# A gated attention and block-quantised feed-forward kernel: fewer warm-up matmuls, all transposes on TensorE, new orders of work and of loads

## The chip, the cores and the metric

The kernel runs on the 8 cores of one Trainium2 chip. Every core has its own TensorE (PE, matmuls), VectorE (DVE), ScalarE (ACT), GpSimd (POOL) and SyncE (SP, which here only issues DMAs), a scratchpad SBUF of 128 partitions and an accumulator PSUM of 8 banks. The batch is split over the cores; each core gets 4 of 32 batches and all the weights, and no core talks to another. The metric is the device time of the slowest core in microseconds (us), the median over runs.

## What is computed

```python
def block_quant(v, m_bits, bk):          # blocks of 32 along the last dimension share an exponent
    amax = jnp.max(jnp.abs(vb), axis=-1, keepdims=True)
    e = jnp.floor(jnp.log2(jnp.maximum(amax, tiny)))
    scale = jnp.exp2(e - m_bits)
    q = jnp.round(vb / scale) * scale
...
h = gelu_tanh(einsum('etd,efd->etf', layernorm(x), ctx))          # x, ctx: (32, 256, 512)
x = x + tanh(g_xattn) * einsum('etf,efd->etd', h, ctx)
x = x + tanh(g_ffn) * (block_quant(gelu(block_quant(layernorm(x)) @ block_quant(w_fc).T + b_fc))
                       @ block_quant(w_proj).T + b_proj)          # w_fc: (2048, 512), w_proj: (512, 2048)
```

## The kernel before

A core has 4 batches of 256 tokens, in 8 token tiles m of 128 (two to a batch). First comes the attention-like part, batch by batch. DVE takes the statistics of a tile (`stats1`), POOL makes the inverse deviation (`norm1`), DVE or ACT writes the normalised tile, PE transposes it (`turn("xn", n)`), ACT copies the transposed tiles from PSUM (`copy`). PE multiplies by ctx (`scores(b)`), ACT applies the tanh gelu (`gelu1`), PE multiplies by ctx again (`mix(m)`), DVE adds the gated result to x (`residual1`). ctx is loaded twice, as `cols` and as `rows`.

Then the second norm: DVE's `stats2(b)`, POOL's `norm2(b)` (four small instructions, lines 297 to 303, the last of which counts up `stat2_ready`), ACT's `norm2(b)` (a pair of instructions that wait for `stat2_ready`). For the quantisation DVE takes the maximum of each block and masks its exponent (`round_x`: `x_max`, a reduction at line 759, and `x_powers`). PE transposes a tile of x2n and adds and subtracts a large multiple of its power of two, which rounds it (`turn("xq", n)`, lines 373 to 375), and ACT copies it to bf16. Batch 3 goes another way: DVE rounds it in five instructions (`round_x16`), and SP transposes it by two DMAs (`turn_by_dma`). The weight w_fc is treated as x2n is: ACT takes magnitudes of a loaded piece (`magnitudes_fc(c)`, line 621), DVE the block maxima and powers (`magic_fc(c)`, lines 807 to 817), PE turns and rounds tile by tile (`turn("fc", n)`). For w_proj ACT takes magnitudes of four quarters (`magnitudes_proj(c)`, line 627), DVE makes scales for halves (`proj_scales`, lines 830 to 842), integers (`proj_int(c)`, line 868) and rounded values (`proj_rounded`).

The feed-forward part has two groups g of 512 tokens. `fc(g, t)` is four matmuls for hidden tile t of 16; `gelu(g, t)` on ACT follows (line 588). In group 0 the hidden tiles share two PSUM banks, so fc(0,t) waits for gelu(0,t-2). ACT takes magnitudes of the gelu values (`magnitudes_four`, line 615, and `magnitudes`, line 604) into `habs`, DVE folds them (`hidden_max(g, c)`), makes scales (`hidden_scales(g)`) and rounds (`round_hidden`, lines 930 and 938). `project` and `finish` multiply by w_proj, 64 matmuls in each group; ACT and POOL add the first group's result to the output, DVE the second's (`residual2`).

Nothing schedules this at run time. Each engine executes its list in the order written, and waits on semaphores at the points written. fc(1,0) waits until all transposed tiles are copied (`copied`) and the two DMA transposes have landed. The loads are issued by SP in the written order on one queue. Place in SBUF: `hid` of group 0 (hidden gelu values in fp32) lies over ctx, that of group 1 over fc_raw; `habs`, shared by both groups, lies over act1. Before PE has work it multiplies dummies (`warm`).

The lines on which the timing of the second norm hangs:

```python
pool.wait_ge(mv2_done, MB * (b + 1))
nc.gpsimd.tensor_scalar(rstd2[:, at], mv2[:, at, 1], 1.0, EPS, ALU.mult, ALU.add).then_inc(eps2_done, 1)
nc.gpsimd.tensor_scalar(shift2[:, at], mv2[:, at, 0], -1.0, 0.0, ALU.mult, ALU.add).then_inc(negated2, 1)
...
act.wait_ge(stat2_ready, b + 1)
```

Of the kernel before, what the change touches and what calls it, by code (L numbers as in the profile page):

```python
# [4 lines left out]
P = 128  # L5
# [15 lines left out]
MB = S // P  # L21
# [15 lines left out]
BY_DMA = 3  # L37
# [4 lines left out]
WARM = (20, 36, 8, 20)  # L42
# [9 lines left out]
TURNS = [("xn", 0, 1), ("xn", 1, 1), ("xn", 2, 2), ("xn", 4, 2), ("xn", 6, 2), ("fc", 0, 2), ("xq", 0, 2),  # L52
         ("fc", 2, 2), ("xq", 2, 2), ("fc", 4, 2), ("fc", 6, 2), ("fc", 8, 2), ("fc", 10, 2), ("fc", 12, 2),
         ("fc", 14, 2), ("xq", 4, 2)]
# [11 lines left out]
def gated_block(nc, x_dram, cols_dram, rows_dram, g_xattn, g_ffn, fc_dram, b_fc, proj_dram, b_proj, out_dram):  # L66
    place = {}

    with ExitStack() as stack:
# [11 lines left out]
        def sem(name):  # L81
# [21 lines left out]
        hid = [sb_over("hid0", [P, HT, TOK], F32, "ctx"), sb_over("hid1", [P, HT, TOK], F32, "fc_raw")]  # L103
# [8 lines left out]
        habs = sb_over("habs", [P, RING, HC, TOK], BF16, "act1")  # L112
# [16 lines left out]
        x16 = sb("x16", [P, MB * (B - BY_DMA), D], BF16)  # L129
        xsteps = sb("xsteps", [P, 3, MB * DB], BF16)  # L130
# [32 lines left out]
        xmax_done, xexp_done, xpower_done, xstep_done, xinv_done, xint_done, x16_done, x16_turned = (  # L163
            sem(n) for n in ("xmax_done", "xexp_done", "xpower_done", "xstep_done", "xinv_done", "xint_done", "x16_done",
                             "x16_turned"))
# [42 lines left out]
        def _(sp):  # L208
# [45 lines left out]
            load_cols(2)
            load_fc(2)
            load_rows(2)
            load_proj(0)
            load_proj(1)
            load_proj(2)
            load_cols(3)  # L260
            load_fc(3)
            load_rows(3)
            load_proj(3)
            load_fc_bias()
            load_fc(4)
            load_proj_bias()
            turn_by_dma(3)
# [10 lines left out]
        def _(pool):  # L278
# [55 lines left out]
            norm2(2)  # L334
            bias_times_gate()
            add_bias(0)
            norm2(3)
# [6 lines left out]
        def _(pe):  # L344
# [34 lines left out]
            def scores(b):  # L379

                pe.wait_ge(copied, TURN["xn", MB * (b + 1) - 1] + 1)
                pe.wait_ge(cols_in[b], 16)
                if b >= RING:
                    pe.wait_ge(act1_ready, b - RING + 1)
                for c in range(FT):
                    for k in range(KT):
                        mm = pe.matmul(ps_h[:, b % RING, c * S:(c + 1) * S], cols[:, b, k, c * P:(c + 1) * P],  # L387
                                       xnT[:, b % RING, k, :], start=(k == 0), stop=(k == KT - 1))
                mm.then_inc(s_ready, 1)

            def mix(m):
                b = m // MB
                pe.wait_ge(act1_ready, b + 1)
# [3 lines left out]
                for c in range(FT):  # L397
# [4 lines left out]
            def fc(g, t):  # L402
                if t == 0:
                    pe.wait_ge(copied, TURN["xq", GT - 1] + 1 if g == 0 else len(TURNS))
                    if g == 1:
                        pe.wait_ge(x16_turned, 16 * MB * (B - BY_DMA))
                if g == 0:
                    pe.wait_ge(copied, TURN["fc", t] + 1)
                    if t == 0:
                        pe.wait_ge(act1_ready, B)  # L410
# [63 lines left out]
            mix(0)  # L474
            turn("xn", 2)
            turn("xn", 3)
            mix(1)
# [5 lines left out]
            scores(2)  # L483
            turn("xn", 6)
            turn("xn", 7)
            turn("fc", 0)
            turn("fc", 1)
            mix(4)
            mix(5)
            turn("xq", 0)  # L490
            turn("xq", 1)
# [7 lines left out]
            mix(6)  # L499
            fc(0, 0)  # L500
            mix(7)
            fc(0, 1)
            turn("fc", 6)
            turn("fc", 7)
            fc(0, 2)
# [4 lines left out]
            fc(0, 5)  # L510
            turn("fc", 10)
            turn("fc", 11)
            fc(0, 6)
            fc(0, 7)
            turn("fc", 12)
            turn("fc", 13)
            for n in range(8, 12):
                fc(0, n)
            turn("fc", 14)
            turn("fc", 15)  # L520
            for n in range(12, 16):
                fc(0, n)
            turn("xq", 4)
            turn("xq", 5)
            for n in range(0, 14):
# [22 lines left out]
        def _(act):  # L548
            def copy(kind, n):
# [4 lines left out]
                if kind == "xn":  # L554
                    b, m = n // MB, n % MB
                    if b >= RING and m == 0:
                        act.wait_ge(s_ready, b - RING + 1)
# [11 lines left out]

            def gelu1(b):  # L570
                act.wait_ge(s_ready, b + 1)
                nc.scalar.activation(act1[:, b], ps_h[:, b % RING, :].rearrange("p (c s) -> p c s", c=FT),  # L572
                                     ACT.Gelu_apprx_tanh).then_inc(act1_ready, 1)
# [21 lines left out]
            def magnitudes(g, n):  # L595
# [8 lines left out]
                nc.scalar.activation(habs[:, c % RING, 2 * k:2 * k + 2, :], upper(hid[g][:, t:t + 2, :]),  # L604
                                     ACT.Abs).then_inc(habs_ready, 1)

            def magnitudes_four(g, c):
# [4 lines left out]
                if n == 0:  # L612
                    act.wait_ge(o_ready, MT)
                act.wait_ge(gelu_done, HT * g + HC * (c + 1))
                nc.scalar.activation(habs[:, n % RING], upper(hid[g][:, HC * c:HC * (c + 1), :]), ACT.Abs).then_inc(habs_ready, 2)  # L615
# [27 lines left out]
            gelu1(0)  # L643
            copy("xn", 2)
            magnitudes_fc(0)
            norm1(2)
# [415 lines left out]
```

## Time and profile before

| | us |
|---|---|
| median of 3 runs (125.8 to 126.01) | 126.0 |
| the profiled execution | 126.12 |
| its span, slowest core (core 2) | 124.3 |
| spans of the other cores | 122.6 to 124.1 |
| busy on core 2: PE | 114.4 |
| DVE | 105.2 |
| ACT | 81.8 |
| POOL | 20.3 |

The span is the time from the first to the last instruction on a core; the profiled execution's own time has 1.8 us more around it. Granted clock of TensorE is full on all cores but for the last 2 to 3 us. A busy share is an average over the whole span, in which different things limit different stages, so the stages have to be looked at one by one. All times below count from the span's start, on core 2 where no core is named.

### The profile page before, as it was taken

How to read it: one execution, taken by the hardware profiler on the slowest of the kernel's cores; microseconds unless marked ns; L12 is line 12 of the kernel's file. 1: busy time of each engine (PE TensorE's matmuls, PEld its weight loads, DVE VectorE, ACT ScalarE, POOL GpSimd, SP SyncE). 2: the span in 40 equal slices, each digit the busy share in tenths (PEclk: the TensorE clock that was granted, in tenths of full speed). 3: DMA queues.
4: the chain of work that ended last, by engine and by line, in shares of the span. 5: the costliest groups of instructions: out<-in, count | busy, mean ns of one | idle time of the engine just before them, and what ended most of it. 6: DMA issues, size and time to landing. Idle time of an engine off the chain costs nothing.

```text
span 124.3 us, 1674 instructions; the slowest of 8 cores (122.6 to 124.3 us)
## 1 busy us (share of the span) xinstructions
PE 114.4 (92%) x595; PEld 68.1 (55%) x602; DVE 105.2 (85%) x171; ACT 81.8 (66%) x94; POOL 20.3 (16%) x44
## 2 busy tenths in 40 slices
PE   4999799999999899999996979699999999999990
PEld 4999557758746784466662626244444444444430
DVE  1714358969999999999999999899999999999972
ACT  4421127399997989999999999679999802600000
POOL 2402004701202600077040000000000000820000
PEclk9999999999999999999999999999999999999998
DMA  3799999999999999409909703820000000498034
GB/s 126 181 243 300 291 289 306 336 323 337 344 328 357 336 325 292 110 0 169 171 11 200 131 0 64 264 94 5 0 0 0 0 0 0 53 134 158 1 154 183
DMA packets 7772, 20.56 MB, mean 165 GB/s; under 512 B 1876, under 2 KB 1876, under 8 KB 6868
## 3 DMA queue, kind: packets, MB, share of 16 engines
q1 hardware_dynamic: 6128, 17.31, 44.0%
q0 software_dynamic: 1632, 3.15, 15.5%
q8 instruction: 5, 0.08, 0.3%
q14 instruction: 3, 0.02, 0.0%
q10 hardware_dynamic: 4, 0.00, 0.0%
HBM read 14.95 MB, written 3.15 MB: 146 GB/s over the span
## 4 chain that ended last, share of the span: by engine, by line
PE 33%; ACT 27%; DMA 23%; SPq 13%; issue 2%; DVE 1%; ACTq 0%
DMA fc_raw<-w_fc_dram 23%; PE ps_t L434 11%; ACT hid L588 7%; PE ps_h L418 6%; PE ps_h L434 6%; PE ps_o L434 6%; PE ps_t L418 6%; ACT habs L615 5%; ACT fcT L561 4%; SPq L223 4%; SPq L210 4%; ACT fcT L621 3%; SPq L213 2%; ACT habs L604 2%; ACT projT L627 2%
## 5 line engine op out<-in xcount | busy, mean ns | idle before, releaser
L418 PE MATMUL ps_h<-xqT,fcT 128*128 128x512 bf16 x92 | 22.3, 379 | 3.4 <-ACT hid L588 2.0
L930 DVE TENSOR_TENSOR hq<-hid,hinv 128x1024 int16<-128x1024 f32 (+3 forms) x14 | 19.2, 1371 | 0.1
L418 PEld LDWEIGHTS ps_h<-xqT,fcT 128*128 128x128 bf16 x96 | 9.2, 97 | 15.9 <-issue 2.7
L588 ACT ACTIVATE hid<-ps_h,fc_bias 128x512 f32<-128x512 f32 x24 | 15.6, 688 | 1.5 <-PE ps_h L418 1.5
L398 PE MATMUL ps_o<-ctx,act 128*128 128x512 f32 x32 | 15.0, 601 | 0.7 <-ACT act L572 0.7
L434 PE MATMUL ps_t<-projT,hq 128*128 128x512 bf16 x62 | 14.5, 379 | 0.1
L387 PE MATMUL ps_h<-norm,ctx 128*128 128x256 f32 x64 | 14.5, 380 | 0.0
L387 PEld LDWEIGHTS ps_h<-norm,ctx 128*128 128x128 f32 x64 | 12.0, 190 | 2.6 <-ACT norm L561 0.8
L615 ACT ACTIVATE habs<-hid 128x2048 bf16<-128x2048 bf16 x6 | 11.5, 1915 | 0.4
L938 DVE TENSOR_TENSOR hq<-hq,hstep 128x1024 bf16<-128x1024 int16 (+3 forms) x14 | 10.8, 768 | 0.5
L434 PEld LDWEIGHTS ps_t<-projT,hq 128*128 128x128 bf16 x64 | 6.3, 98 | 7.5
L321 POOL DMA_DIRECT2D out_dram<-x2n x4 | 3.5, 922 | 41.7 <-ACT x2n L631 41.4
L621 ACT ACTIVATE fcT<-fc_raw 128x2048 bf16<-128x2048 bf16 (+1 forms) x5 | 7.9, 1570 | 2.7 <-DMA fc_raw<-w_fc_dram 2.7
L373 PE MATMUL ps_t<-eye,fc_raw 128*128 128x128 f32 x64 | 9.6, 273 | 0.0
L807 DVE TENSOR_TENSOR fcT<-fcT 128x512 bf16<-128x512 bf16 (+5 forms) x25 | 8.0, 321 | 1.8 <-ACT fcT L621 1.1
L458 PE MATMUL ps_o<-magic 128*128 128x128 bf16 x84 | 7.8, 274 | 1.8 <-DVE magic L955 1.8
L373 PEld LDWEIGHTS ps_t<-eye,fc_raw 128*128 128x128 f32 x64 | 7.9, 140 | 2.9 <-ACT fcT L561 0.3
L398 PEld LDWEIGHTS ps_o<-ctx,act 128*128 128x128 f32 x32 | 5.8, 190 | 6.7 <-issue 4.8
L722 DVE BATCH_NORM_STATS2 bn<-x 128x6 f32<-128x512 f32 x8 | 5.3, 688 | 4.9 <-DMA x<-x_dram 4.8
L736 DVE SCALAR_TENSOR_TENSOR x<-ps_o,gate,x 128x512 f32<-128x512 f32 x8 | 5.8, 744 | 3.6 <-PE ps_o L398 3.6
L458 PEld LDWEIGHTS ps_o<-magic 128*128 128x128 bf16 x84 | 7.3, 128 | 1.8 <-DVE magic L955 1.8
L561 ACT CAST fcT<-ps_t 128x1024 bf16<-128x1024 f32 x8 | 8.0, 1004 | 0.0
(90 smaller groups left out, 188.6 us busy)
## 6 DMA issues: line engine op xcount, KB each, us to landing
fc_raw<-w_fc_dram SPq DMA_DIRECT2D x3, 1024.0 KB, 28.2
x<-x_dram SPq DMA_DIRECT2D x8, 256.0 KB, 8.1
ctx<-cols_dram SPq DMA_DIRECT2D x4, 512.0 KB, 14.3
ctx<-rows_dram SPq DMA_DIRECT2D x4, 512.0 KB, 17.3
proj_front<-w_proj_dram SPq DMA_DIRECT2D x2, 1024.0 KB, 24.0
proj_tail<-w_proj_dram SPq DMA_DIRECT2D x2, 1024.0 KB, 28.2
x<-y_bias POOLq DMA_DIRECT2D x2, 1024.0 KB, 7.9
out_dram<-x SPq DMA_DIRECT2D x8, 256.0 KB, 2.6
```

What stands on the lines that cost most here:

```text
L373: pe.matmul(whole[:, k, :], src[:, k * P:(k + 1) * P], eye[:], is_transpose=True, start=(k == 0), stop=False)
L387: mm = pe.matmul(ps_h[:, b % RING, c * S:(c + 1) * S], cols[:, b, k, c * P:(c + 1) * P], xnT[:, b % RING, k, :], start=(k == 0), stop=(k = ...
L398: mm = pe.matmul(ps_o[:, m % MIX_RING, :], act1[:, b, c, m % MB * P:(m % MB + 1) * P], rows[:, b, c, :], start=(c == 0), stop=(c == FT - 1))
L418: mm = pe.matmul(hidden_bank(g, t), fcT[:, k, t * P:(t + 1) * P], xqT[:, k, TOK * g:TOK * (g + 1)], start=(k == 0), stop=(k == KT - 1))
L434: mm = pe.matmul(result_bank(GT * g + m), hq[g][:, t, m * P:(m + 1) * P], projT[:, t, :], start=(t == 0), stop=(t == HT - 1))
L458: pe.matmul(ps_o[:, 0, :P], magic16[:], magic16[:], start=True, stop=True)
L561: nc.scalar.copy(dst.rearrange("p k (c n) -> p c k n", c=count), ps_t[:, bank:bank + count]).then_inc(copied, 1)
L588: nc.scalar.activation(hid[g][:, t, :], hidden_bank(g, t), ACT.Gelu, bias=fc_bias[:, t:t + 1]).then_inc(gelu_done, 1)
L615: nc.scalar.activation(habs[:, n % RING], upper(hid[g][:, HC * c:HC * (c + 1), :]), ACT.Abs).then_inc(habs_ready, 2)
L621: nc.scalar.activation(fcabs[:, t:end], upper(fc_raw[:, t:end]).rearrange("p t (k n) -> p t k n", k=KT), ACT.Abs).then_inc(fcabs_ready, 1)
L930: nc.vector.tensor_tensor(hq[g][:, at, tok].bitcast(I16), hid[g][:, at, tok], hinv[:, tok].unsqueeze(1).broadcast_to([P, end - t, tok.stop ...
L938: nc.vector.tensor_tensor(hq[g][:, at, tok], hq[g][:, at, tok].bitcast(I16), hstep[:, tok].unsqueeze(1).broadcast_to([P, end - t, tok.stop ...
```

## The change

- Warm-up matmuls: 20, 18, 8 and 12 in place of 20, 36, 8 and 20.
- The first scores go to two PSUM banks, one for each half of the context, with a gelu of 256 columns for each; the first half of mix(0) and mix(1) is multiplied ahead of the turns of tiles 2 and 3.
- `hid` of group 0 lies over fc_raw, that of group 1 over ctx; `habs` becomes two tensors, one over the rows half of ctx, one over act1. Magnitudes of group 0 wait for four mixes in place of eight; gelu(1,8) waits for the four uses of group 0's magnitudes.
- Tiles 6 and 7 of x2n are turned on PE and copied by ACT like the others. The DMA transposes, `round_x16` and their tensors are gone; round_x(3) is a reduction and a mask.
- SP's loads come in another order. With sizes in MB it is now: x0, x1 (0.25 each), cols 0 (0.5), x3, x2, rows 0, x4, x5, cols 1, x7, fc 0 (0.5), x6, rows 1, fc 1 (0.5), fc 2 (1), cols 2, proj 0 (1), proj 1 (1), cols 3, fc 3 (1), rows 2, proj 2 (1), b_fc, fc 4 (1), proj 3 (1), rows 3, b_proj. Through proj 1 these are 8.5 MB, before they were 9 MB; through fc 3 they are 10, before 11.5.
- POOL does norm2(3) ahead of the bias work. PE, ACT and DVE follow new orders.

```diff
-WARM = (20, 36, 8, 20)
+WARM = (20, 18, 8, 12)
...
-         ("fc", 14, 2), ("xq", 4, 2)]
+         ("fc", 14, 2), ("xq", 4, 2), ("xq", 6, 2)]
...
-        hid = [sb_over("hid0", [P, HT, TOK], F32, "ctx"), sb_over("hid1", [P, HT, TOK], F32, "fc_raw")]
+        hid = [sb_over("hid0", [P, HT, TOK], F32, "fc_raw"), sb_over("hid1", [P, HT, TOK], F32, "ctx")]
...
-        habs = sb_over("habs", [P, RING, HC, TOK], BF16, "act1")
+
+        habs = [sb_over("habs0", [P, RING, HC, TOK], BF16, "ctx", B * D * FT * 4), sb_over("habs1", [P, RING, HC, TOK], BF16, "act1")]
...
+        def scores_bank(b, c):
+
+            return ps_h[:, b % RING if b > 0 else c, c * S:(c + 1) * S]
...
-            turn_by_dma(3)
...
             norm2(2)
+            norm2(3)
             bias_times_gate()
             add_bias(0)
-            norm2(3)
...
+            def mix_first():
+
+                pe.wait_ge(act1_ready, 1)
+                pe.wait_ge(rows_in[0], 16)
+                for m in range(MB):
+                    pe.matmul(ps_o[:, m, :], act1[:, 0, 0, m * P:(m + 1) * P], rows[:, 0, 0, :], start=True, stop=False)
...
+                if g == 1 and t == HT // 2:
+                    act.wait_ge(habs_used, NC)
...
-                if g == 0 and n == 0:
-                    act.wait_ge(o_ready, MT)
+                if n == 0:
+                    act.wait_ge(o_ready, MT if g == 1 else MB * RING)
...
             def round_x(b):
                 x_max(b)
-                if b >= BY_DMA:
-                    round_x16(b)
-                else:
-                    x_powers(b)
+                x_powers(b)
```

What the new orders move, at three places. First ScalarE from the magnitudes of the first two quarters of w_proj (`projT<-proj_front`) to the table load ahead of group 0's gelus; `fcT<-fc_raw` are magnitudes of w_fc, `ps_t` on the right of an arrow is a copy of turned tiles, `act<-ps_h` a gelu1. Before:

```order
L627 ACTIVATE projT<-proj_front 128x16x128 x2
L561 CAST xqT<-ps_t 128x2x4x128
L627 ACTIVATE projT<-proj_tail 128x16x128
L581 ACTIVATE x2n<-x,shift,rstd 128x512 x2
L561 CAST fcT<-ps_t 128x2x4x128
L621 ACTIVATE fcT<-fc_raw 128x4x4x128
L572 ACTIVATE act<-ps_h 128x512
L561 CAST xqT<-ps_t 128x2x4x128
L593 ACT_TABLE_LOAD
```

and now:

```order
L640 ACTIVATE projT<-proj_front 128x16x128 x2
L567 CAST fcT<-ps_t 128x2x4x128
L567 CAST xqT<-ps_t 128x2x4x128
L583 ACTIVATE act<-ps_h 128x512
L634 ACTIVATE fcT<-fc_raw 128x4x4x128
L583 ACTIVATE act<-ps_h 128x512
L606 ACT_TABLE_LOAD
L606 ACTIVATE spare<-power 128x1
L567 CAST fcT<-ps_t 128x2x4x128
L640 ACTIVATE projT<-proj_tail 128x16x128
L567 CAST fcT<-ps_t 128x2x4x128
```

The magnitudes of w_proj's third quarter and the norm2(2) pair (`x2n<-x`) have moved behind the fourth piece of w_fc, the copy of xq 2 and gelu1(2) ahead of it. Second, ScalarE in the middle of group 0, around the two norm pairs. Before:

```order
L588 ACTIVATE hid_49<-ps_h,fc_bias 128x512 x2
L581 ACTIVATE x2n<-x,shift,rstd 128x512 x2
L561 CAST fcT<-ps_t 128x2x4x128
L588 ACTIVATE hid_49<-ps_h,fc_bias 128x512
L561 CAST fcT<-ps_t 128x2x4x128
```

and now:

```order
L592 ACTIVATE x2n<-x,shift,rstd 128x512 x2
L628 ACTIVATE habs_53<-hid_49 128x2048
L567 CAST fcT<-ps_t 128x2x4x128
L601 ACTIVATE hid_49<-ps_h,fc_bias 128x512 x2
L592 ACTIVATE x2n<-x,shift,rstd 128x512 x2
L567 CAST fcT<-ps_t 128x2x4x128
L601 ACTIVATE hid_49<-ps_h,fc_bias 128x512 x2
```

The last norm pair stands behind gelu(0,9), where it stood behind gelu(0,5), and the pair of batch 2 has come in between. Third, VectorE at the statistics of the last batch (`bn<-x`, `mv<-bn`). Before, they stood ahead of the scales of w_proj's second half (`projT<-projT` and the small rows of pexp):

```order
L736 SCALAR_TENSOR_TENSOR x<-ps_o,gate,x 128x512
L743 BN_STATS bn<-x 128x6 x2
L746 BN_AGGR mv<-bn 128x2 x2
L830 TENSOR_TENSOR projT<-projT 128x8x256
L830 TENSOR_TENSOR projT<-projT 128x4x256
```

and now:

```order
L749 SCALAR_TENSOR_TENSOR x<-ps_o,gate,x 128x512 x2
L756 BN_STATS bn<-x 128x6 x2
L759 BN_AGGR mv<-bn 128x2 x2
L880 TENSOR_TENSOR hmax<-habs_53 128x1024
L863 TENSOR_TENSOR projT<-proj_tail,pinv 128x16x128
L774 TENSOR_REDUCE xmax<-x2n 128x32
```

They have moved behind those scales and behind magic_fc(4); hidden_max(0,0) and proj_int(2) follow them at once, and round_x(2) comes after these.

## Rows read from the trace of the kernel before

**Rows 1.** Chain that ended last, in order of time: start, us, what.

```profile
17.31 28.25 DMA fc_raw<-w_fc_dram
...
45.58 1.91 ACT fcT L621
...
79.46 1.90 PE ps_h L418 x8
...
121.11 0.75 DVE x L950
```

**Rows 2.** Timeline of core 0: start, us, instructions, [idle before <- releaser]; ACT, PE.

```profile
44.42 1.91 ACT L621 ACTIVATE fcT<-fc_raw 128x2048 bf16<-128x2048 bf16 x1
...
78.42 1.90 PE L418 MATMUL ps_h<-xqT,fcT 128*128 128x512 bf16 x8 [1.16 <-ACT xqT L561]
```

**Rows 3.** Windows: us, PE, PEld, DVE, ACT, POOL busy, clock, DMA share, GB/s.

```profile
46.00:80.00 34.00, 30.66 (x158) 16.95 (x160) 32.81 (x49) 32.93 (x37) 5.98 (x7) 1.00 0.59 129
```

**Rows 4.** The page's costliest groups: the warm-up matmuls.

```profile
L458 PE MATMUL ps_o<-magic 128*128 128x128 bf16 x84 | 7.8, 274 | 1.8 <-DVE magic L955 1.8
```

**Rows 5.** Loads of w_proj: SP timeline, DMA issue with us to landing, ACT timeline.

```profile
11.34 2.81 SPq L223 DMA_DIRECT2D proj_front<-w_proj_dram  x2
...
proj_front<-w_proj_dram SPq DMA_DIRECT2D x1, 1024.0 KB, 23.2
...
37.98 1.91 ACT L627 ACTIVATE projT<-proj_front 128x2048 bf16<-128x2048 bf16 x1 [0.71 <-DMA proj_front<-w_proj_dram]
...
40.80 1.91 ACT L627 ACTIVATE projT<-proj_tail 128x2048 bf16<-128x2048 bf16 x1
```

**Rows 6.** Timeline of ACT: a norm2 pair, a copy, gelus of group 0.

```profile
42.62 1.50 ACT L581 ACTIVATE x2n<-x,shift,rstd 128x512 f32<-128x512 f32 x2
...
68.73 1.01 ACT L561 CAST fcT<-ps_t 128x1024 bf16<-128x1024 f32 x1
69.62 1.40 ACT L588 ACTIVATE hid<-ps_h,fc_bias 128x512 f32<-128x512 f32 x2
```

**Rows 7.** Timeline of DVE between 30 and 64 us.

```profile
30.31 1.91 DVE L759 TENSOR_REDUCE xmax<-x2n 128x32 f32<-128x1024 f32 x1
...
39.92 1.22 DVE L830 TENSOR_TENSOR projT<-projT 128x2048 bf16<-128x2048 bf16 x1 [0.30 <-ACT projT L627]
...
44.07 4.50 DVE L868 TENSOR_TENSOR projT<-proj_front,pinv 128x2048 int16<-128x2048 f32 x2
...
51.26 1.95 DVE L807 TENSOR_TENSOR fcT<-fcT 128x1024 bf16<-128x1024 bf16 x5
...
53.46 0.74 DVE L736 SCALAR_TENSOR_TENSOR x<-ps_o,gate,x 128x512 f32<-128x512 f32 x1
54.12 1.27 DVE L743 BATCH_NORM_STATS2 bn<-x 128x6 f32<-128x512 f32 x2
...
55.52 2.72 DVE L830 TENSOR_TENSOR projT<-projT 128x2048 bf16<-128x2048 bf16 x4
...
59.52 1.95 DVE L807 TENSOR_TENSOR fcT<-fcT 128x1024 bf16<-128x1024 bf16 x5
...
61.72 2.28 DVE L874 TENSOR_TENSOR projT<-projT,pstep 128x4096 bf16<-128x4096 int16 x1
```

**Rows 8.** Timeline of POOL: instructions of norm2(1), norm2(2) and norm2(3).

```profile
30.75 0.19 POOL L298 TENSOR_SCALAR shift<-mv 128x2 f32<-128x2 f32 x1
...
39.97 1.22 POOL L298 TENSOR_SCALAR shift<-mv 128x2 f32<-128x2 f32 x1
...
57.45 0.71 POOL L300 TENSOR_TENSOR rstd<-rstd,power 128x2 f32<-128x2 f32 x1
58.24 0.19 POOL L303 TENSOR_TENSOR shift<-shift,rstd 128x2 f32<-128x2 f32 x1
```

**Rows 9.** Timeline of the tail: PE and DVE.

```profile
107.10 7.07 PE L434 MATMUL ps_h<-projT,hq 128*128 128x512 bf16 x32
...
115.41 0.69 DVE L938 TENSOR_TENSOR hq<-hq,hstep 128x1024 bf16<-128x1024 int16 x1
```

More of the change, by code:

```diff
@@ L396, in mix @@
                     pe.wait_ge(x2_ready, m - MIX_RING + 1)
-                for c in range(FT):
+                for c in range(1 if b == 0 else 0, FT):
                     mm = pe.matmul(ps_o[:, m % MIX_RING, :], act1[:, b, c, m % MB * P:(m % MB + 1) * P],
@@ L482, in _ @@
             mix(3)
-            scores(2)
             turn("xn", 6)
             turn("xn", 7)
+            turn("xq", 0)
+            turn("xq", 1)
             turn("fc", 0)
             turn("fc", 1)
[L488 to L491, printed above, removed]
+            scores(2)
             turn("fc", 2)
@@ L510, in _ @@
             fc(0, 5)
+            mix(6)
+            fc(0, 6)
+            fc(0, 7)
+            mix(7)
             turn("fc", 10)
             turn("fc", 11)
-            fc(0, 6)
-            fc(0, 7)
+            fc(0, 8)
+            fc(0, 9)
             turn("fc", 12)
             turn("fc", 13)
-            for n in range(8, 12):
-                fc(0, n)
+            fc(0, 10)
+            fc(0, 11)
             turn("fc", 14)
             turn("fc", 15)
-            for n in range(12, 16):
-                fc(0, n)
+            fc(0, 12)
+            fc(0, 13)
             turn("xq", 4)
             turn("xq", 5)
+            fc(0, 14)
+            fc(0, 15)
+            turn("xq", 6)
+            turn("xq", 7)
             for n in range(0, 14):
@@ L693, in _ @@
             magnitudes(0, 6)
+            copy("xq", 4)
             gelu(0, 14)
@@ L700, in _ @@
             magnitudes_four(1, 0)
-            for n in range(5, 10):
+            for n in range(5, 12):
                 gelu(1, n)
             magnitudes_four(1, 1)
-            gelu(1, 10)
-            gelu(1, 11)
-            magnitudes_four(1, 2)
             gelu(1, 12)
             gelu(1, 13)
+            magnitudes_four(1, 2)
             magnitudes(1, 6)
@@ L879, in hidden_max @@
                 n = NC * g + c
-                four = habs[:, n % RING]
+                four = habs[g][:, n % RING]
                 dve.wait_ge(habs_ready, 2 * n + 2)
@@ L969, in _ @@
             magic_fc(0)
-            magic_fc(1)
+            round_x(0)
             residual1(2)
@@ L973, in _ @@
             stats2(1)
-            round_x(0)
+            magic_fc(1)
             magic_fc(2)
             round_x(1)
-            residual1(4)
-            residual1(5)
-            stats2(2)
             proj_scales(0)
             proj_int(0)
+            magic_fc(3)
+            residual1(4)
             proj_int(1)
-            round_x(2)
+            proj_rounded(0)
+            residual1(5)
+            magic_fc(4)
+            stats2(2)
+            proj_scales(1)
             residual1(6)
-            magic_fc(3)
             residual1(7)
             stats2(3)
-            proj_scales(1)
-            magic_fc(4)
-            proj_rounded(0)
             hidden_max(0, 0)
             proj_int(2)
+            round_x(2)
+            round_x(3)
+            hidden_max(0, 1)
             proj_int(3)
-            hidden_max(0, 1)
-            round_x(3)
             hidden_max(0, 2)
```

134 lines of the change are left out of this document (57 added, 77 removed).

## The prediction

> **What bounds the kernel now.** I read the chain of waits first. It runs from the landing of the fourth piece of w_fc, fc_raw chunk 3, through an unbroken row of ScalarE (ACT) work to TensorE's (PE) first matmul of the second half, fc(1,0), and from there through PE alone to the last residual [rows 1]. Next the same two rows on another core: from the start of that chunk's magnitudes to fc(1,0) core 2 takes 79.46 - 45.58 = 33.9 us and core 0 takes 78.42 - 44.42 = 34.0 us, although their data land 1.2 us apart [rows 1, 2]. So the time is the landing of a weight, plus a ScalarE queue 33.9 us long, plus what follows fc(1,0). The busy times by stage agree: from 46 to 80 us ACT is busy for 32.9 of 34 us, PE for 30.7 [rows 3]. What follows fc(1,0) is 64 + 128 matmuls at 0.216 us, or 41.5 us, and PE has next to no idle time there: 79.46 + 41.6 = 121.1, where the last residual starts [rows 1]. Between that and the 126.12 us of the profiled execution lie 5.0 us (residual, store, what is outside the span), which the change leaves alone. The profiled execution is 0.1 us above the median of 126.0. The question is when fc(1,0) starts.
>
> **The front end costs and gives nothing.** The change takes out 26 of 84 warm-up matmuls, at 7.8 / 84 = 0.093 us each about 2.4 us of PE time [rows 4]. Some 1.3 us of it reaches the first scores, since the first tile must still be normalised and copied; the two half gelus and the split mix move the first mix forward a little further. All of it ends in a wait for data: scores(2) and scores(3) need cols 2 and cols 3, and the magnitudes of proj 1 need that weight. Its cover is the load queue. The transfers themselves are in one queue that PE's speed does not move. If PE's clock stayed at its lower level longer for the missing warm-ups, the same slack of about a microsecond at each of these waits would take it.
>
> **New landing times.** SP issues the loads in a new order and the bytes leave in that order, so I read a landing by its place in MB. Before, proj 0 completes 8 MB of loads at 11.34 + 23.2 = 34.5 us, and proj 1 completes 9 MB at 38.0 us, when ACT stops waiting for it [rows 5]. By 10 MB, where proj 2 ends, ACT starts on it at 40.8 [rows 5]. In the new order proj 1 completes 8.5 MB, so it lands at (34.5 + 38.0) / 2 = 36.25 us; cols 3 completes 9 MB at 38.0; fc_raw chunk 3 completes 10 MB at 40.8 instead of 45.6.
>
> **The ScalarE path.** From chunk 3's magnitudes to fc(1,0) the old queue is 33.9 us. The new queue has in addition the magnitudes of proj 2 (1.91, back to back 1.8), the pair of norm2(2) (1.50, back to back 1.4) and the copy of xq 6 (0.9), and has lost the copy of xq 2 (0.9) to the time before chunk 3 [rows 5, 6]. That is 33.9 + 1.8 + 1.4 + 0.9 - 0.9 = 37.1. Alone it would give fc(1,0) at 40.8 + 37.1 = 77.9, a gain of 1.6 us. The two turns of xq 6 and 7 that replace the DMA transposes cost PE 1.7 us, but PE had 3.3 us of idle time from 46 to 80 [rows 3], and the last of them stands beside ACT's last gelus and magnitudes of the first half; with that cover gone they would add up to 1.7.
>
> **The path through VectorE and GpSimd.** Here the gain is lost. norm2(3) on ACT has moved behind gelu(0,9). From its start to fc(1,0) ACT has what it had from the copy of fc 12 on, 79.40 - 68.73 = 10.7, less about 0.3 by which the pair of gelus at 69.62 waited for PE, plus the norm pair 1.4 and one more copy 0.9: 12.7 us [rows 6]. By the ACT path it would start at 77.9 - 12.7 = 65.2. It needs stat2 of batch 3, which four GpSimd (POOL) instructions make out of stats2(3) of VectorE (DVE). DVE works without a gap from proj 1's magnitudes on: 36.25 + 1.94 = 38.2. In its queue up to the end of stats2(3) stand, by [rows 7]: proj_scales(0) 4.15 (39.92 to 44.07), proj_int 2 x 2.2, magic_fc(3) and (4) 2 x 2.2 (51.26 to 53.46), four residuals 4 x 0.67, proj_rounded(0) 2.2, stats2(2) 1.4, proj_scales(1) 4.0 (55.52 to 59.52) and stats2(3) 1.5: together 24.7. So stats2(3) ends at 62.9.
>
> Then POOL. In the trace its second instruction of a norm2, L298, takes 0.19 us while DVE runs a reduction (L759, 1.91 us long), but 1.22 us when it starts 0.05 us after a DVE tensor_tensor with both inputs in SBUF (L830, 1.22 us): it ends when that one ends [rows 7, 8]. In the new order stats2(3) is followed on DVE by hidden_max(0,0), about 0.7 us, and by proj_int(2), 2.28 us, both tensor_tensor on two SBUF tensors. POOL's first instruction waits out the one, its second the other; the third and fourth (57.45 to 58.43 [rows 8]) add 0.95. That is 0.6 + 2.25 + 0.95 = 3.8, so stat2 is ready at 66.7 to 66.8. No row shows POOL beside L868 itself. The ends of the bound are no block by it (L298 then 0.2, stat2 at 64.8, ahead of ACT, and 0 lost) and a block for its whole length (1.6 lost). I take the whole: the nearest row, L830, is the same operation from the same memory.
>
> The Trainium skill, "SBUF — State Buffer", section "Who interferes with whom", says that a DVE instruction with two SBUF inputs holds the read interface shared with GpSimd for its whole length and a GpSimd instruction that reads SBUF blocks behind it; by that L868 blocks whatever its speed, and the result is the later one. Had only DVE's fast modes blocked, it would be the earlier one, since L868 runs at half the rate of L830. The row on L298 agrees with the rule and cannot tell the two readings apart.
>
> **The sum.** 66.75 + 12.7 = 79.45 for fc(1,0), against 79.46: the landing 36.25, magnitudes 1.94, DVE 24.7, POOL 3.85, ACT 12.7. ACT stands idle ahead of norm2(3) for about 1.6 us, which is what chunk 3's earlier landing had bought. The last magnitudes of group 0 then end near 78.4, and hidden_max(0,3) starts with them as before (78.5). The 2.3 us that round_x16 no longer takes are covered: they are spent on residuals and stats2(3), now later in the queue, and on waiting for those magnitudes. In the tail PE needs round 6 at 107.10 + 6 x 1.73 = 117.5 and DVE has it at 116.1, 1.4 us ahead [rows 9], and both ends keep their places. The separate habs and the exchanged homes of hid add one wait: gelu(1,8), for the last use of group 0's magnitudes. hidden_max(0,3) has them used at about fc(1,0), and gelu(1,8) comes eight fc tiles of 4 x 0.216 later, 7 us: nothing. add_bias and the first stores move behind norm2(3) on POOL, and only the last residuals and the added results, after all of fc(1,n), wait for them: nothing. Result: 126.12 + 0.0, in the median's terms **126.0 us**.
>
> **Rivals.**
> *No block behind proj_int(2)*: ACT does not wait, fc(1,0) at 77.9, then 126.0 - 1.6 = 124.4. Everything in the ACT path speaks for it; the row on L298 speaks against it. DVE's tail would follow, since hidden_max(0,3) could start at 77.2 and its slack of 1.4 would shrink to about 1. The skill's rule, named above, speaks against this rival too.
> *Proj 1 lands late* (slower): the order of bytes isn't the order of landing, and proj 1 lands anywhere between 36.25 and the old 38.0. Its place is the wait ahead of its magnitudes; all of the DVE, POOL and ACT path hangs on it one for one, up to +1.7, 127.7. It is slower from a landing at 36.5 on. For it speaks that landings before are uneven (8 to 9 MB took 3.5 us, 9 to 10 MB 2.8); against it that core 0 has its data a microsecond earlier than core 2.
> *Proj 1 lands early or DVE's queue is shorter* by 0.7: 125.3.
>
> **Chances.** The forecast with its block and a landing within 0.7 us has 0.55 (its own range 125.4 to 126.6), of which 0.14 lie below by over 0.2%, 0.27 within it and 0.14 above. No block 0.18, late landing 0.17, early landing 0.07, and 0.03 for mixtures of them that cancel, near 126.0. Faster by over 0.2% (0.25 us, about what a measurement of this kernel tells from no change): 0.14 + 0.18 + 0.07 = 0.39. Within: 0.27 + 0.03 = 0.30. Slower: 0.14 + 0.17 = 0.31. The range reaches from no block, 124.2, to most of the late landing, 127.2.
>
> **What would show it.** In the new trace: magnitudes of proj 1 start at 36.2 after a wait for a DMA; those of chunk 3 at 40.8; stats2(3) ends at 62.9 on DVE; POOL's L292 (the old L298) of batch 3 lasts about 2 us and ends with proj_int(2); ACT waits about 1.6 us ahead of norm2(3) for POOL; fc(1,0) starts at 79.5; PE is gapless after it. If L292 takes 0.2 us there, the time is 124.4. The forecast is wrong too if another wait on ACT between 41 and 79 us exceeds half a microsecond, or if hidden_max(0,3) starts more than 0.5 us after fc(1,0), where it led by 0.9 before: then DVE's slack of 1.4 is gone and it sets the tail.

## The result, and the profile after

The changed kernel takes 127.25 us (median of 20 runs) beside 126.03 us of the kernel before in the same comparison (20 runs): a ratio of 1.0064, with a 95% interval of 1.0035 to 1.0094. It is slower by 0.6%, and 0.05 us outside the range that was given. The ratios, and the times, spans and clocks given below, leave out executions and cores in which a die shows a much lower granted clock (some took about 144 us); the ratios also leave out executions over 1.5% above the fastest or with one die over 1% longer, which for the changed kernel are six more of the 20, all with cores that show the loss described below, so that 1.0064 understates it: the medians are 1.0% apart.

The page of the kernel after, for its profiled execution of 127.13 us: the span, busy times, TensorE's granted clock in 40 slices, and the shares of the chain that ended last.

```profile
span 125.3 us, 1654 instructions; the slowest of 8 cores (123.0 to 125.3 us)
...
PE 115.8 (92%) x581; PEld 68.9 (55%) x588; DVE 103.5 (83%) x167; ACT 83.0 (66%) x96; POOL 21.6 (17%) x44
...
PEclk9999999999999999999999999679999999999999
...
PE 80%; ACT 10%; POOL 3%; DVE 3%; issue 2%; POOLq 0%; ACTq 0%
```

Two slices of the clock row, from about 78 to 85 us, show less than 9: TensorE ran below its upper level there. The view of the cores of the same execution, with each core's span and mean granted clock:

```profile
core 0: 125.3 us, clock 0.986
core 1: 123.8 us, clock 1.000
core 2: 124.4 us, clock 0.986
core 3: 123.4 us, clock 0.997
core 4: 124.5 us, clock 0.995
core 5: 124.9 us, clock 0.986
core 6: 123.0 us, clock 1.000
core 7: 123.6 us, clock 1.000
```

Cores 0, 2 and 5 stand at 0.986, and two of these are the slowest of the chip. Now the end of the chain of waits on core 0 (start, us, what), which answers to [rows 1]:

```profile
78.63 2.75 PE ps_h L417 x8
...
121.97 0.75 DVE x L945
```

The eight matmuls of fc(1,0) took 1.90 us before [rows 1] and take 2.75 now. From fc(1,0) to the last residual core 0 needs 121.97 - 78.63 = 43.34 us, where core 2 needed 121.11 - 79.46 = 41.65 before [rows 1]: 1.69 us more for the same work. The windows of core 0 around that place (stretch, its length, busy us with counts of PE, weight loads, DVE, ACT and POOL, then the clock, the share of DMA time and GB/s):

```profile
76.20:78.60 2.40, 0.35 (x2) 0.00 (x0) 1.30 (x3) 2.34 (x3) 0.00 (x0) 1.00 1.12 201
78.60:82.90 4.30, 4.05 (x12) 1.60 (x14) 4.06 (x8) 1.37 (x2) 0.00 (x0) 0.61 0.84 278
```

The same stretch on core 1, whose fc(1,0) starts at 78.91, in the same columns:

```profile
78.90:83.20 4.30, 4.29 (x20) 1.98 (x21) 4.06 (x8) 2.69 (x4) 0.00 (x0) 1.00 0.82 275
```

In 4.3 us core 1 gets through 20 matmuls, core 0 through 12, at a mean granted clock of 0.61: for most of the stretch the clock is at 1.2 GHz, for the rest at 2.4. Eight matmuls fewer, at the 0.216 us that one takes at 2.4 GHz, are 1.7 us. That is the whole excess of core 0's tail, and cores 2 and 5 lose the same 1.69 us. Core 1's last residual starts at 120.56, that is 41.65 us behind its fc(1,0), just as before.

What PE did ahead of it, in the timeline of core 0 (start, us, instructions, idle before and its releaser):

```profile
78.63 2.75 PE L417 MATMUL ps_h<-xqT,fcT 128*128 128x512 bf16 x8 [2.08 <-ACT xqT L567]
```

PE had ended the turn of xq 7 and stood still for 2.08 us until ScalarE had copied xq 6 and 7 to SBUF. Before, it stood for 1.16 us at that place [rows 2]. The start of fc(1,0) hardly moved: on the eight cores it is at 77.7 to 79.3 us now, with a mean of 78.43, and was at 77.6 to 79.5 before, with a mean of 78.59.

How it came to that start. DVE, POOL and ACT of core 0 in the changed kernel, by their timelines, which answer to [rows 6 to 8]. ACT first:

```profile
32.90 3.72 ACT L640 ACTIVATE projT<-proj_front 128x2048 bf16<-128x2048 bf16 x2
...
38.99 1.91 ACT L634 ACTIVATE fcT<-fc_raw 128x2048 bf16<-128x2048 bf16 x1
...
65.69 1.52 ACT L592 ACTIVATE x2n<-x,shift,rstd 128x512 f32<-128x512 f32 x2 [1.71 <-POOL shift L297]
...
74.42 0.99 ACT L567 CAST xqT<-ps_t 128x1024 bf16<-128x1024 f32 x1
75.32 1.27 ACT L601 ACTIVATE hid<-ps_h,fc_bias 128x512 f32<-128x512 f32 x2
76.62 1.06 ACT L617 ACTIVATE habs<-hid 128x1024 bf16<-128x1024 bf16 x1
77.58 0.99 ACT L567 CAST xqT<-ps_t 128x1024 bf16<-128x1024 f32 x1
```

DVE:

```profile
36.66 2.74 DVE L825 TENSOR_TENSOR projT<-projT 128x2048 bf16<-128x2048 bf16 x4 [1.92 <-ACT projT L640]
...
59.75 0.75 DVE L749 SCALAR_TENSOR_TENSOR x<-ps_o,gate,x 128x512 f32<-128x512 f32 x1 [0.35 <-PE ps_o L399]
60.41 1.28 DVE L756 BATCH_NORM_STATS2 bn<-x 128x6 f32<-128x512 f32 x2
61.61 0.30 DVE L759 BATCH_NORM_AGGREGATE mv<-bn 128x2 f32<-128x6 f32 x2
61.83 0.66 DVE L880 TENSOR_TENSOR hmax<-habs 128x1024 bf16<-128x1024 bf16 x1
62.40 2.28 DVE L863 TENSOR_TENSOR projT<-proj_tail,pinv 128x2048 int16<-128x2048 f32 x1
64.60 1.90 DVE L774 TENSOR_REDUCE xmax<-x2n 128x32 f32<-128x1024 f32 x1
```

POOL:

```profile
62.00 0.54 POOL L291 TENSOR_SCALAR rstd<-mv 128x2 f32<-128x2 f32 x1 [4.45 <-DVE mv L759]
62.61 2.12 POOL L292 TENSOR_SCALAR shift<-mv 128x2 f32<-128x2 f32 x1
...
65.46 0.19 POOL L297 TENSOR_TENSOR shift<-shift,rstd 128x2 f32<-128x2 f32 x1
```

Chunk 3's magnitudes (L634) start at 38.99 without a wait, 5.4 us ahead of the 44.42 of this core before [rows 2], and all of that is spent again before fc(1,0) (78.63, against 78.42). The last visible piece is ACT's wait of 1.71 us for POOL, whose L292 runs from 62.61 to 64.73, while DVE's proj_int(2) (L863) ends at 64.68.

### The profile page after: what moved, and what is told of

The parts are those of the page before. It is cut to its first block, busy times and chain, and to the rows that moved or that the text cites. A ratio compares the mean times of both kernels' runs of the same rounds, so it can differ in the third digit from the quotient of the medians.

```text
span 125.3 us, 1654 instructions; the slowest of 8 cores (123.0 to 125.3 us)
## 1 busy us (share of the span) xinstructions
PE 115.8 (92%) x581; PEld 68.9 (55%) x588; DVE 103.5 (83%) x167; ACT 83.0 (66%) x96; POOL 21.6 (17%) x44
## 4 chain that ended last, share of the span: by engine, by line
PE 80%; ACT 10%; POOL 3%; DVE 3%; issue 2%; POOLq 0%; ACTq 0%
PE ps_h L417 12%; PE ps_h L381 11%; PE ps_t L433 11%; PE ps_o L399 10%; PE ps_t L417 6%; PE ps_h L433 6%; PE ps_o L433 5%; PE ps_t L367 5%; PE ps_o L457 5%; PE ps_t L353 3%; ACT hid L601 3%; PE ps_t L369 2%; PE ps_t L368 2%; POOL shift L292 2%; ACT habs L617 2%
## 5 line engine op out<-in xcount | busy, mean ns | idle before, releaser
L417 PE MATMUL ps_h<-xqT,fcT 128*128 128x512 bf16 x93 | 23.1, 390 | 3.3 <-ACT xqT L567 2.1
L399 PE MATMUL ps_o<-ctx,act 128*128 128x512 f32 x28 | 13.1, 595 | 0.7 <-issue 0.7
L628 ACT ACTIVATE habs<-hid 128x2048 bf16<-128x2048 bf16 x6 | 11.4, 1908 | 0.1
L634 ACT ACTIVATE fcT<-fc_raw 128x2048 bf16<-128x2048 bf16 (+1 forms) x5 | 7.8, 1567 | 1.2 <-DMA fc_raw<-w_fc_dram 1.1
L417 PE MATMUL ps_t<-xqT,fcT 128*128 128x512 bf16 x31 | 8.2, 404 | 0.2 <-issue 0.2
L291 POOL TENSOR_SCALAR rstd<-mv 128x2 f32<-128x2 f32 x4 | 2.1, 517 | 36.8 <-DVE mv L759 36.8
L774 DVE TENSOR_REDUCE xmax<-x2n 128x32 f32<-128x1024 f32 x4 | 7.6, 1901 | 0.6 <-ACT x2n L592 0.4
L399 PEld LDWEIGHTS ps_o<-ctx,act 128*128 128x128 f32 x28 | 5.2, 190 | 5.3 <-issue 3.8
## 6 DMA issues: line engine op xcount, KB each, us to landing
fc_raw<-w_fc_dram SPq DMA_DIRECT2D x3, 1024.0 KB, 25.2
```

The costliest lines, as they stand in the source:

```text
L399: mm = pe.matmul(ps_o[:, m % MIX_RING, :], act1[:, b, c, m % MB * P:(m % MB + 1) * P], rows[:, b, c, :], start=(c == 0), stop=(c == FT - 1))
L417: mm = pe.matmul(hidden_bank(g, t), fcT[:, k, t * P:(t + 1) * P], xqT[:, k, TOK * g:TOK * (g + 1)], start=(k == 0), stop=(k == KT - 1))
L628: nc.scalar.activation(habs[g][:, n % RING], upper(hid[g][:, HC * c:HC * (c + 1), :]), ACT.Abs).then_inc(habs_ready, 2)
L634: nc.scalar.activation(fcabs[:, t:end], upper(fc_raw[:, t:end]).rearrange("p t (k n) -> p t k n", k=KT), ACT.Abs).then_inc(fcabs_ready, 1)
```

## The experiments

Three readings stood against each other. **Clock**: the loss is made in the gap ahead of fc(1,0), where the idle time costs the clock. **Warm-ups**: it comes from having fewer of them. **Block**: what eats the gain ahead of fc(1,0) is POOL behind a DVE tensor_tensor. Unless something else is said, an edit is made to the changed kernel.

### Filling the gap

```diff
+            def fill(count):
+                pe.wait_ge(x2_ready, MT)
+                warm(count)
...
             turn("xq", 7)
+            fill(30)
```

> The changed kernel with 30 dummy matmuls of 128 columns (about 1.65 us) between the turn of xq 7 and fc(1,0), where PE sat idle for 2.08 us. Theory G (the idle time right ahead of fc(1,0) lets TensorE's clock fall to its lower level, which costs 1.7 us on the cores hit, and nothing else is wrong): granted clock 1.0 on all cores, fc(1,0) where it was (78.6 on a core like core 0), PE gapless behind it, median 125.8 to 126.0, ratio to before 0.997 to 1.001. Rival F (the clock falls for what lies earlier, or for another reason): three or so cores still show 0.986, and the median stays at 127.2, ratio 1.006 or more.

Measured: a ratio of 0.9985 (0.9952 to 1.0018) to the kernel before, with times of 125.6 to 126.1 us, and 125.95 for the profiled execution. All cores of it have a clock of 0.995 or more. PE's timeline of core 0 shows the dummies in the gap:

```profile
76.83 1.84 PE L457 MATMUL ps_o<-magic 128*128 128x128 bf16 x30
...
79.07 1.90 PE L417 MATMUL ps_h<-xqT,fcT 128*128 128x512 bf16 x8 [0.40 <-ACT xqT L572]
```

fc(1,0) starts no earlier here (79.07, against 78.63), and yet the kernel is faster by 1.0064 - 0.9985 = 0.8% than without the dummies, since the eight matmuls take their 1.90 us again. No difference from the kernel before is left outside the interval, and over all executions the cores of the changed kernel that kept their clock took 123.6 us on average, as much as with the dummies (123.5) and as in the kernel before (123.5). The slowdown is the clock.

### DVE's reduction ahead of its tensor_tensors

In DVE's order the reduction of round_x(2) comes right behind stats2(3), ahead of hidden_max(0, 0) and proj_int(2).

```diff
             stats2(3)
+            round_x(2)
             hidden_max(0, 0)
             proj_int(2)
-            round_x(2)
```

> The changed kernel with round_x(2) moved ahead of hidden_max(0,0) and proj_int(2) on VectorE, so that a reduction follows stats2(3) and not two tensor_tensor instructions. Theory P (GpSimd's four instructions of norm2(3) wait for the running VectorE tensor_tensor, and ScalarE's 1.7 us of idle time ahead of norm2(3) come from that alone): the second of the four takes 0.2 us, ScalarE waits under 0.3 us there, and fc(1,0) starts 1.4 to 1.7 us earlier than in the changed kernel, near 77.0 on a core like core 0. With the clock at its upper level throughout: median 124.3, ratio 0.987. If the clock falls all the same ahead of or in fc(1,n): 125.6 to 126. Rival Q (POOL is slow there for its own sake): the second instruction still takes 2 us and the time stays at 127.2.

Measured: 0.9873 (0.9832 to 0.9915), with times of 124.1 to 124.9 us. DVE and POOL of core 2, in one timeline each. DVE:

```profile
62.51 1.87 DVE L774 TENSOR_REDUCE xmax<-x2n 128x32 f32<-128x1024 f32 x1
```

POOL:

```profile
62.68 0.19 POOL L291 TENSOR_SCALAR rstd<-mv 128x2 f32<-128x2 f32 x1 [4.10 <-DVE mv L759]
62.95 0.19 POOL L292 TENSOR_SCALAR shift<-mv 128x2 f32<-128x2 f32 x1
...
63.87 0.20 POOL L297 TENSOR_TENSOR shift<-shift,rstd 128x2 f32<-128x2 f32 x1
```

The same L292 takes 0.19 us beside a reduction instead of 2.12 beside proj_int(2), the four instructions are through in 1.4 us instead of 3.65, and ACT no longer waits for them. fc(1,0) starts at 75.7 to 77.5 us on the eight cores (mean 76.4, 2.0 earlier). The idle time ahead of it has shrunk too, to 1.51 to 1.70 us, and no core of this profiled execution has lost its clock (0.995 or more; in two other executions one and two cores did). The block was real, and worth what it was priced at and a little more. The Trainium skill, "SBUF — State Buffer", section "Who interferes with whom", has a tensor_reduce never in GpSimd's way and a tensor_tensor on two SBUF inputs in the way of its reads: both halves of it stand in these rows, 0.19 and 2.12 us.

### Both together

`fill` is the one of the first experiment.

```diff
             turn("xq", 7)
+            fill(20)
...
             stats2(3)
+            round_x(2)
             hidden_max(0, 0)
             proj_int(2)
-            round_x(2)
```

> Both edits: round_x(2) ahead of hidden_max(0,0), and 20 dummy matmuls (1.1 us) ahead of fc(1,0). Theories G and P together: clock 1.0 on all cores, fc(1,0) at 77.0, median 124.3, ratio 0.985 to 0.989. If G is false but P true: as the reduction alone, 125.6 to 126 with clocks of 0.986. If both are false: 127.2.

Measured: 0.9821 (0.9777 to 0.9865), with times of 123.8 to 124.1 us. Core 7, the slowest one, by PE's timeline:

```profile
75.58 1.28 PE L457 MATMUL ps_o<-magic 128*128 128x128 bf16 x20
...
77.25 1.90 PE L417 MATMUL ps_h<-xqT,fcT 128*128 128x512 bf16 x8 [0.39 <-ACT xqT L572]
```

All eight cores lie between 121.0 and 122.3 us. This version beats both kernels: the one before by 1.8%. Its interval overlaps that of the reduction moved alone, so what the dummies add to that is not shown in the time; no core lost its clock here, where three of 40 did there. It was run twice more:

> The kernel of both edits once more (round_x(2) ahead of hidden_max(0,0), 20 dummies ahead of fc(1,0)), to narrow its interval beside the copy moved: 124.1, ratio 0.982 to 0.987, clock 1.0 on all cores.

Its cores took 120.7 to 122.7 us in the profiled execution; there is no time of all eight and no ratio. And once more:

> The kernel of both edits (reduction moved, 20 dummies), again beside it: 124.1, ratio 0.982 to 0.987, clock 1.0 on all undisturbed cores.

Its times are 123.9 and 124.35 us, with cores of 120.8 to 122.6 us and clocks of 0.994 or more; two times give no ratio. Both agree with the first.

### The warm-ups put back

```diff
-WARM = (20, 18, 8, 12)
+WARM = (20, 36, 8, 20)
```

> The changed kernel with the old numbers of warm-up matmuls (20, 36, 8, 20). Theory G says the warm-ups have nothing to do with it: the first scores come 1.3 us later, the landings of cols 3, proj 1 and the fourth piece of w_fc still decide, fc(1,0) unchanged within 0.2 us, the clock falls near 80 us on some cores as in the changed kernel, median 127.0 to 127.4, ratio 1.006. Rival W (the missing warm-ups are what lets the clock fall later): clocks 1.0, median 126.0.

Measured: 1.0123 (1.0086 to 1.0159), median 127.67. The cores with and without a fall are still there; in the view of the cores:

```profile
core 0: 123.5 us, clock 1.000
core 1: 125.4 us, clock 0.986
...
core 3: 125.7 us, clock 0.986
```

So the missing warm-ups did not cause the falls: 15 of 48 cores lost their clock over all executions, 51 of 154 without the added warm-ups. Nothing is gained by putting them back. That it costs anything is not shown: the intervals of this and of the changed kernel overlap, fc(1,0) starts at 78.41 on average (78.43 without them), and the cores that kept their clock took 123.5 us on average, against 123.6.

### The loads in the order of before

SP issues the loads as the kernel before does, everything else as in the changed kernel.

```diff
+            load_cols(2)
             load_fc(2)
-            load_cols(2)
+            load_rows(2)
             load_proj(0)
             load_proj(1)
+            load_proj(2)
             load_cols(3)
             load_fc(3)
-            load_rows(2)
-            load_proj(2)
+            load_rows(3)
+            load_proj(3)
...
```

> The changed kernel with the loads in the order of before. If the gain that the change had to give lies in the earlier landing of the fourth piece of w_fc (theory L), the list of ScalarE starts on it at about 45.6 instead of 40.8 on a late core and takes its 37 us from there: fc(1,0) at 82 to 83, median 129 to 131, the upper end where TensorE's clock falls as well. Rival (the order of loads matters little, since the VectorE queue sets the pace in any case): 127.2 to 128.

Measured: one time, 133.12 us, with cores of 127.8 to 131.2 us; no ratio. In the profiled execution six cores took 129.0 to 129.9. ACT's timeline of core 7:

```profile
44.49 1.91 ACT L634 ACTIVATE fcT<-fc_raw 128x2048 bf16<-128x2048 bf16 x1 [3.87 <-DMA fc_raw<-w_fc_dram]
```

fc(1,0) starts at 84.44 us there, 6.0 us later than on the same core of the changed kernel (78.40), and ACT stands for 3.87 us ahead of chunk 3, which its new order of work takes early. The new load order is worth that much to the new order of work. It is more than was expected, because the expectation took 37 us from chunk 3's magnitudes to fc(1,0), as the prediction did: this core takes 39.95 us (44.49 to 84.44), and 39.5 in the changed kernel (38.94 to 78.40). The clock fell in this execution as well, but mostly elsewhere. On five of the six cores PE had stood idle for 2.55 to 3.29 us at about 38 to 41 us, and all five then show a low clock between 40 and 48 us (a mean of 0.62 to 0.82 in the first four of these microseconds); on the sixth, idle for 1.41 us there, it stayed up. Behind the 2.08 us ahead of fc(1,0) only core 6 fell. With one time behind it, the direction is shown and the size is rough.

### The turns alone, in the kernel before

The kernel before, with xq 6 and 7 turned on TensorE instead of by DMA, and no other part of the change.

```diff
-         ("fc", 14, 2), ("xq", 4, 2)]
+         ("fc", 14, 2), ("xq", 4, 2), ("xq", 6, 2)]
...
-            turn_by_dma(3)
...
             turn("xq", 5)
+            turn("xq", 6)
+            turn("xq", 7)
...
             copy("xq", 4)
+            copy("xq", 6)
...
-                if b >= BY_DMA:
-                    round_x16(b)
-                else:
-                    x_powers(b)
+                x_powers(b)
```

> The kernel before with this one part of the change: tiles 6 and 7 of x2n turned on TensorE behind tile 5 and copied by ScalarE behind the copy of tile 4, round_x(3) a reduction and a mask, no DMA transposes. Theory: VectorE's 2.3 us are not on the path (hidden_max(0,3) waits for ScalarE), TensorE's 1.73 us and the second copy are, since nothing else stands between: fc(1,0) 1.6 us later, median 127.6, ratio 1.013, and the idle time ahead of fc(1,0) stays at 1.1 to 1.3 us, so the clock stays up. Rival (VectorE's saved time reaches the end): 126.0 or less.

Measured: 1.0124 (1.0084 to 1.0165), median 127.58, with clocks of 0.994 or more on all cores of all executions. DVE's timeline of core 7 shows it waiting for the last magnitudes of the first half:

```profile
77.52 0.69 DVE L886 TENSOR_TENSOR habs<-habs 128x1024 bf16<-128x1024 bf16 x1 [1.84 <-ACT habs L603]
```

fc(1,0) starts at 80.12 on that core, behind an idle time of 1.10 us. Turning all of x2n on TensorE costs 1.5 us when it is done alone, by two turns and the copy behind them; in the changed kernel the earlier data pay for it.

### The gap alone, in the kernel before

A second Abs of the same 1024 columns, into memory that nobody reads, ahead of ACT's last magnitudes of the first half. It lengthens PE's idle time ahead of fc(1,0), delays fc(1,0) and the last magnitudes by about a microsecond, and leaves the work behind them as it was.

```diff
+        waste = sb("waste", [P, 2, TOK], BF16)
...
+                if twice:
+                    nc.scalar.activation(waste[:], upper(hid[g][:, t:t + 2, :]), ACT.Abs)
...
-            magnitudes(0, 7)
+            magnitudes(0, 7, twice=True)
```

> The kernel before with 1.0 us of extra ScalarE work (magnitudes of 1024 columns into a scratch tensor) ahead of the last magnitudes of group 0, so that TensorE idles about 2.3 us and not 1.3 ahead of fc(1,0). Theory G (a gap of that length is enough for the clock to fall on some of the cores, with nothing else of the change present): two or three of eight cores at 0.986, the fall about 80 us, median 127.6 to 128, ratio 1.013 to 1.016. Rival F (the gap alone does not do it, it takes what else the change did): clock 1.0 everywhere, only the microsecond is added, 127.0, ratio 1.008.

Measured: 1.0159 (1.0113 to 1.0205), median 128.13. PE's timeline of core 0:

```profile
79.29 3.41 PE L419 MATMUL ps_h<-xqT,fcT 128*128 128x512 bf16 x8 [2.11 <-ACT xqT L562]
```

The view of the cores, of those that fell and one that did not:

```profile
core 0: 125.9 us, clock 0.986
...
core 2: 126.1 us, clock 0.986
core 3: 126.5 us, clock 0.980
...
core 5: 124.3 us, clock 1.000
core 6: 125.9 us, clock 0.982
```

So the fall appears in the kernel before too, with none of the change in it, when the idle time is 2.1 us long. That its cost is the clock's and not only the delay's, the next run tells:

```diff
+            def fill(count):
...
             turn("xq", 5)
+            fill(30)
```

> The same with 30 dummy matmuls ahead of fc(1,0). Theory G: the extra microsecond stays and the fall goes, clock 1.0 on all cores, median 127.0, ratio 1.008. Rival F: the same 127.0 with and without the dummies, so that this run and the one without them do not differ.

Measured, with the same extra Abs in it: 1.0056 (1.0019 to 1.0093), median 126.8, with all clocks of the profiled execution at 0.997 or more. PE's timeline:

```profile
79.49 1.90 PE L419 MATMUL ps_h<-xqT,fcT 128*128 128x512 bf16 x8 [0.43 <-ACT xqT L567]
```

The delay by the Abs is the 0.56%, some 0.7 us; the clock is the rest, 128.13 - 126.8 = 1.3 us.

Every execution, not only the profiled one, has the mean clock of each core on record. A core that lost its clock for as long as core 0 above shows 0.987 or less, and the others 0.990 or more. Counted over all executions, by PE's idle time ahead of fc(1,0) in the profiled one:

| idle time, us | kernel | cores that lost the clock |
|---|---|---|
| 0.4 to 1.0 | the five runs with dummies | 0 of 308 |
| 1.10 | turns alone; the copy first (next experiment) | 0 of 164 |
| 1.16 | before | 7 of 462 |
| 1.51 to 1.70 | reduction first | 3 of 40 |
| 2.07 to 2.08 | changed; warm-ups put back | 66 of 202 |
| 2.10 to 2.11 | before with the extra Abs | 18 of 48 |

Where in such an execution the clock fell is known only for the profiled ones. The count rises with the idle time, within each of the two kernels and across them.

### A shorter gap by an earlier copy

DVE's order as in the second experiment, and ACT's copy of xq 6 ahead of its last magnitudes.

```diff
+            copy("xq", 6)
             magnitudes(0, 7)
-            copy("xq", 6)
```

> The changed kernel with round_x(2) ahead of hidden_max(0,0) as before, no dummies, and ScalarE's copy of xq 6 ahead of the last magnitudes of group 0. Theory: fc(1,0) starts about 0.6 us earlier than with the reduction moved alone (the copy then waits for TensorE's turn), the gap ahead of it shrinks to about 1.0 us, so the clock stays up without dummies; hidden_max(0,3) starts 0.9 later and VectorE's lead in the tail is used up, so that only part of the 0.6 us arrives: 123.6 to 124.1, ratio 0.980 to 0.985. Rival (VectorE is not near the bound): 123.5, all of it arrives. Rival (VectorE sets the tail outright): 124.4 or more.

Measured: no time of all eight cores; four cores of the profiled execution took 122.1 to 122.9 us, which decides nothing. Run again:

> The kernel with the reduction and the copy of xq 6 moved, again, because its first times are disturbed. As before: 123.6 to 124.1, ratio 0.980 to 0.985, if part of the 0.6 us arrives; 123.5 if all; 124.4 or more if VectorE sets the tail.

Measured: 0.9947 (0.9912 to 0.9982), with times of 125.0 to 126.3 us: "VectorE sets the tail outright", the rival that was put at 124.4 or more. The idle time ahead of fc(1,0) is down to 1.10 us, and fc(1,0) starts at 75.2 to 77.0 (mean 76.3), only 0.1 us earlier than with the magnitudes first, not 0.6. And the kernel is 0.7% slower than that one; the two intervals just touch, but the cores took 122.7 us on average, against 121.7 there. The chain of waits ends elsewhere (start, us, what):

```profile
117.94 0.34 DVE hq L925
...
118.31 0.29 DVE hq L933
...
118.60 1.32 DVE x L945 x2
```

The last magnitudes start 1.7 us later (a mean of 76.1, against 74.4), since the copy ahead of them waits for PE's last turn. DVE begins on scales and rounding later, and its rounding now ends last. The slack of 1.4 us that DVE had in the tail [rows 9] is used up by that. Dummies in the gap are the better cure: they cost ACT and DVE nothing.

## Why the prediction missed

Forecast 126.0 us, measured 127.25. The likeliest case was "no change", with a range whose upper end came from a late landing; the time came out above it by another way.

**The step that failed: the tail behind fc(1,0).** The prediction priced it at 192 matmuls of 0.216 us and took it for untouched, "PE is gapless after it". It counted what the change does to PE's work there, which is nothing, and not what it does to the idle time just ahead. That grew from 1.16 to 2.08 us. ACT now has one more copy, that of xq 4 (74.42), between magnitudes and the last two gelus, so that its gelus, magnitudes and last copy end 0.9 us later behind PE's last turn. The prediction had this copy, at 0.9 us on ACT's path; that PE stands idle for as much longer, and what its clock does then, is in none of its terms or rivals. The clock fell on three of eight cores of the profiled execution (51 of 154 over all), and for 12 matmuls of core 0 the price was about 0.36 us instead of 0.216: 43.34 us where 41.65 had been read. Since the slowest core decides, the loss on the chip is somewhat less than the 1.7 us of a core that falls: filling the gap gave back 0.8% of the time, 1.0 us. With it filled the kernel stands at 0.9985, so that the rest of the sum, which said no change, holds as a number; how far it holds in its terms, the next paragraphs say.

**Landings, mis-sized.** Proj 1 was put at 36.25 us. On core 0 it landed at about 33.7 (issued at 11.4, 22.3 us to landing), and ACT, busy with proj 0 until then, took it at 34.8 without a wait; the latest landing of the eight was at 35.0, on core 3. Chunk 3 was put at 40.8; ACT waited for it on three cores, until 38.8, 39.0 and 39.8. Reading a landing by its place in MB from another order of issues was 1 us late or more. DVE so started at 36.66 instead of 38.2, took 25.2 us instead of 24.7 (0.35 of it a wait for mix(7)), and ended stats2(3) at 61.9 instead of 62.9.

**POOL's block, right in place and size.** On core 0 L292 takes 2.12 us and ends with proj_int(2); stat2 came 3.75 us after stats2(3), against 3.85. The wait of ACT is 1.71, against about 1.6. The reordered DVE queue confirms it by its absence. So of the rivals, "no block" was wrong for this kernel and describes its second experiment: it gave that one 124.4, and 124.1 to 124.9 was measured.

**fc(1,0), nearly right, and in part by luck.** From norm2(3) to it 12.9 us, against 12.7. On core 0 it starts at 78.63, against 79.45 in the forecast, by the early landings; over the eight cores its mean is 0.16 us earlier than before. The forecast was read on the latest core. The latest of the changed kernel, core 4, has fc(1,0) at 79.33, and there errors cancel: DVE starts 0.9 us early, at 37.28, its queue is 0.6 us longer than the sum of 24.7 has it, and the way from norm2(3) 0.2 us longer. The prediction's wait for proj 1 happened on one core only (0.52 us, core 3), and the late landing, its slower rival, was not the cause of the slower result.

**Front end, warm-ups, turns.** Fewer warm-ups cost nothing, as put: adding them back does not help. The turns and the copy were priced at 0.9 us on ACT's path and up to 1.7 on PE's; alone they cost 1.5 us in the kernel before.

**The tail of DVE.** It was called safe with 1.4 us of slack, and in the changed kernel it is: core 1's tail is as long as before. The run with the copy ahead shows how near the edge that is.

## What to carry to other kernels

When a change moves the start of a TensorE stretch, read the idle time ahead of it on every core and ask what the clock does behind it: a gap that merely grows from 1.2 to 2.1 us can cost more than it lasts, and some 20 dummy matmuls in it cost nothing, since PE was waiting. When a chain passes through a short GpSimd instruction, put a reduction and not a two-input tensor_tensor beside it on VectorE. With eight cores the slowest one decides, so that an effect which hits three of them is an effect on the time.

## What the runs showed of the hardware that was not expected

- **The clock is lost behind about 2.1 us of idle PE, on some cores only.** With 2.08 us of idle time 3 of 8 cores fell in the profiled execution, and a third of the cores over all; with 1.16 us none of 8, and 7 of 462; with 2.55 to 3.29 us (the old loads) all five cores of one execution. It is a chance that grows with the idle time, and these runs show no length at which it begins. Five cores with the same 2.08 us kept their clock. What tells the cores apart stays open. The Trainium skill, "TensorE: Matmul & The Clock Gate", Part 1, says that "the default state is throttled, and activity releases the throttle"; the dummies agree with it, as activity without any use kept 2.4 GHz in both kernels in which they were tried.
- **The fall comes with the work, not with the gap.** In core 0 the window of the gap (76.2 to 78.6 us) shows a granted clock of 1.00, the next one 0.61. The loss is then the same on all three cores, 1.69 us.
- **A GpSimd instruction of 0.19 us took 2.12.** It was held by the 2.28 us tensor_tensor of f32 in, int16 out that runs beside it on VectorE.
